# The values of a batch one iteration later, and the output projection in float16 halves

## What was changed

The projection of v moves from the iteration before a batch's attention into it, and most of the product with v moves one iteration later; TensorE's list is cut finer. The product with z reads y from PSUM on VectorE and writes it to SBUF, so ScalarE's copy of y is gone; instead ScalarE makes a float16 high half of the product and VectorE a float16 low half. Wo is scaled by a power of two and split into two float16 halves once, and the output projection is three float16 products in place of one in float32; the scales of v and Wo are taken out in the addition of the residual. The addition of epsilon to the variance passes from GpSimd to VectorE. The second transpose, the router and the expert choice move into the experts' iteration. xT gets a second buffer, y_sb goes from two buffers to one, and the orders on all engines are changed.

```diff
 
-NORM, HEAD, SUM, OUT, EXP = "first norm", "projections", "row sums", "after attention", "experts"
+NORM, HEAD, VAL, SUM, OUT, EXP = "first norm", "q and k", "v", "row sums", "after attention", "experts"
 SLOTS = [
-    [("q", HEAD), ("rowsum", SUM), ("k", HEAD), ("up", EXP)],
-    [("wo", OUT)],
-    [("v0", HEAD), ("v1", HEAD), ("v2", HEAD)],
-    [("x2T", OUT), ("v3", HEAD), ("down", EXP), ("router", OUT), ("xT", NORM)],
+    ("s0", VAL), ("q", HEAD), ("rowsum", SUM), ("x2T", EXP), ("k", HEAD), ("router", EXP), ("y1", OUT),
+    ("s1", VAL), ("v0", VAL), ("y2", OUT), ("v1", VAL),
+    ("s2", VAL), ("up", EXP), ("y3", OUT), ("v2", VAL), ("v3", VAL),
+    ("s3", VAL), ("xT", NORM), ("wo", OUT), ("y0", SUM), ("down", EXP),
 ]
 BANKS = 3
-WEIGHT_PAIRS = ("qk", "v")
-SAME_BANK = {"router": "down"}
+WEIGHT_GROUPS = ("qk", "v", "o")
+SAME_BANK = {"router": "x2T"}
+NO_BANK = {f"{c}{n}" for c in "sy" for n in range(4)}
 
 
 
 Iteration = namedtuple("Iteration", "b parity attends parts first_bank before")
...
+        xT_hi = [sb(f"xT_hi{i}", [P, L], F16) for i in range(2)]
+        xT_lo = [sb(f"xT_lo{i}", [P, L], F16) for i in range(2)]
         qk_parts = sb("qk_parts_sb", [P, 2, 2, QT, L], F16)
         q_stack = [sb(f"q_stack{i}", [P, PAIRS, L], F16) for i in range(2)]
         k_stack = [sb(f"k_stack{i}", [P, PAIRS, L], F16) for i in range(2)]
         v_sb = [sb(f"v_sb{i}", [P, T, H * DV]) for i in range(2)]
         a_sb = [sb(f"a_sb{i}", [P, PAIRS, 2, P + HC]) for i in range(2)]
-        y_sb = [sb(f"y_sb{i}", [P, PAIRS, L]) for i in range(2)]
+        y_sb = sb("y_sb", [P, PAIRS, L])
+        y_hi = sb("y_hi", [P, PAIRS, L], F16)
+        y_lo = sb("y_lo", [P, PAIRS, L], F16)
         rowsum = sb("rowsum", [P, 2 * L])
         sums = sb("sums", [P, T * H])
...
 
-            def inverse_deviation(count, mv, mv_done, var, var_done, rstd, rstd_done):
-
-                reach_apart(pool, mv_done, count, consts_done)
-                pool.tensor_scalar(var[:, :], mv[:, :, 1], LN_EPS, None, ALU.add).then_inc(var_done, 1)
+            def inverse_deviation(count, var, var_done, rstd, rstd_done):
+
                 reach_apart(pool, var_done, count, consts_done)
                 pool.tensor_tensor(rstd[:, :], var[:, :], minus_half[:, :], ALU.pow).then_inc(rstd_done, 1)
...
+                    if p % 2 == 0:
+                        reach(act, pv_done[p // 2], b - 1)
                     nc.scalar.activation(a_sb[par][:, p, :, P:P + HC], ps_s[p % 2][:, :, 0:HC], ACT.Square, bias=1.0,
                                          scale=t_scale[:, 0:1]).then_inc(squared[p], 1)
 
-                def copy_y(g, ahead, side):
-
-                    reach(act, pv_done[g], b + ahead)
-                    if g == 0:
-                        reach(act, unit_done["wo"], b + (ahead - 2))
-                    nc.scalar.activation(y_sb[side][:, 2 * g:2 * g + 2, :], ps_y[:, :, :], ACT.Copy
-                                         ).then_inc(y_copied[g], 1)
+                def high_y(g):
+
+                    reach(act, y_normed[g], b - 1)
+                    reach(act, unit_done["wo"], b - 2)
+                    nc.scalar.activation(y_hi[:, 2 * g:2 * g + 2, :], y_sb[:, 2 * g:2 * g + 2, :], ACT.Copy
+                                         ).then_inc(y_hi_done[g], 1)
 
...
+                    half = i // T
+                    reach(act, unit_done[f"v{i}"], b + 1)
+                    reach(act, pv_done[2 * half + 1], b - 1)
+                    nc.scalar.activation(v_sb[par][:, i % T, half * 512:(half + 1) * 512], ps(f"v{i}")[:, :],
+                                         ACT.Copy).then_inc(v_ready[i], 1)
...
                         last = dve.bn_aggr(mv[:, t, :], bn[:, t, :])
                     last.then_inc(mv_done, 1)
+                    reach_apart(dve, mv_done, done, consts_done)
+                    dve.tensor_scalar(var[:, :], mv[:, :, 1], LN_EPS, None, ALU.add).then_inc(var_done, 1)
 
...
                     reach(dve, z_widened, times(32, b, -1))
-                    reach(dve, y_copied[g], b - 1)
-                    part = y_sb[par][:, 2 * g:2 * g + 2, :]
-                    dve.tensor_tensor(part, z_wide[:, 2 * g:2 * g + 2, :], part, ALU.mult).then_inc(y_normed[g], 1)
-
-                if it.attends:
-                    add_one(0)
+                    reach(dve, pv_done[g], b - 1)
+                    dve.tensor_tensor(y_sb[:, 2 * g:2 * g + 2, :], ps_y[:, :, :], z_wide[:, 2 * g:2 * g + 2, :],
+                                      ALU.mult).then_inc(y_normed[g], 1)
+
+                def low_y(g):
+
+                    reach(dve, y_hi_done[g], b - 1)
+                    reach(dve, unit_done["wo"], b - 2)
+                    dve.tensor_tensor(y_lo[:, 2 * g:2 * g + 2, :], y_sb[:, 2 * g:2 * g + 2, :],
+                                      y_hi[:, 2 * g:2 * g + 2, :], ALU.subtract).then_inc(y_split[g], 1)
+
+                if b == -2:
...
+                    maxima(0)
+                if EXP in it.parts:
+                    reach(dve, unit_done["x2T"], b - 3)
+                    norm(x1, mv2, rstd2, rstd2_done, xn2, xn2_done, b - 2)
                 if b == -1:
                     maxima(1)
+                if HEAD in it.parts:
+                    low_part("q", 0)
+                if isinstance(b, int) and b == 0:
+                    maxima(2)
+                if it.attends:
+                    add_one(0)
+                    add_one(1)
+                if OUT in it.parts:
+                    normalise(0)
+                if b == -1:
+                    scale_weights(1)
+                if EXP in it.parts:
+                    if isinstance(b, int) and b == 3:
+                        dve.wait_ge(rest_loaded, 16 * 6)
+                    reach(dve, unit_done["router"], b - 2)
+                    dve.tensor_tensor(scores[:, :], ps("router")[0:1, L:L + E], br_sb[:, :], ALU.add).then_inc(scored, 1)
+                    reach_apart(dve, scored, b - 2, consts_done)
+                    dve.max(best[:, :], scores[:, :]).then_inc(best_done, 1)
+                    reach_apart(dve, best_done, b - 2, consts_done)
+                    dve.max_index(best_at[:, :], best[:, :], scores[:, :]).then_inc(chosen, 1)
+                if isinstance(b, int) and b == 0:
+                    scale_weights(2)
+                if it.attends:
+                    add_keys(0)
+                if OUT in it.parts:
+                    low_y(0)
+                    normalise(1)
                 if NORM in it.parts:
                     reach(dve, x_loaded[par], times(8, b, 4 - par))
                     reach(dve, xn_done, b + 2)
-                    moments(x_in[par], bn1, bn1_done, mv1, mv1_done, b + 3)
-                if HEAD in it.parts:
-                    low_part("q", 0)
-                if b == -1:
-                    scale_weights(1)
-                if OUT in it.parts:
-                    normalise(0)
-                    normalise(1)
-                    normalise(2)
-                    normalise(3)
+                    moments(x_in[par], bn1, bn1_done, mv1, mv1_done, var1, var1_done, b + 3)
+                if it.attends:
+                    add_one(2)
+                if b == -2:
+                    scale_weights(0)
                 if HEAD in it.parts:
                     low_part("k", 1)
-                if it.attends:
-                    add_one(1)
-                if b == -2:
-                    maxima(0)
+                if OUT in it.parts:
+                    low_y(1)
+                if b == -1:
+                    finish_scales(1)
+                if OUT in it.parts:
+                    normalise(2)
+                if isinstance(b, int) and b == 0:
+                    finish_scales(2)
+                if it.attends:
+                    add_one(3)
+                if b == -1:
+                    split_weights("v")
+                if it.attends:
+                    add_one(4)
                 if SUM in it.parts:
                     reach(dve, sums_loaded, times(32, b, 0))
                     reach(dve, z_done, b - 1)
...
                     reach(dve, denom_done, b + 0)
                     reach(dve, z_out, times(16, b, -1))
                     dve.reciprocal(z[:, :], denom[:, :]).then_inc(z_done, 1)
-                if it.attends:
-                    add_one(2)
-                    add_one(3)
-                    add_keys(0)
-                if b == -1:
-                    finish_scales(1)
+                if OUT in it.parts:
+                    normalise(3)
+                if NORM in it.parts:
+                    reach(dve, unit_done["xT"], b + 2)
+                    norm(x_in[par], mv1, rstd1, rstd1_done, xn, xn_done, b + 3)
+                if isinstance(b, int) and b == 1:
+                    split_weights("o")
+                if OUT in it.parts:
+                    low_y(2)
+                    low_y(3)
+                if b == -2:
+                    finish_scales(0)
```

(131 more changed lines are left out.)

202 lines of the change are left out of this document (95 added, 107 removed).

## The program it belongs to

```python
def reference(x, Wq, Wk, Wv, Wo, Wr, br, W1, b1, W2, b2):   # x: (32, 256, 128)
    h = layernorm(x)
    q, k = heads(h @ Wq), heads(h @ Wk)        # 16 heads of 16 features
    v = heads(h @ Wv)                          # 16 heads of 64 values
    qf, kf = taylor_exp(q), taylor_exp(k)      # [1, x/d^(1/4), vec(x x^T)/sqrt(2d)]
    A = tril(qf @ kf.T)
    z = 1 / (sum(qf * cumsum(kf)) + 1e-12)
    x = x + merge((A @ v) * z) @ Wo            # Wo: (1024, 128)
    h = layernorm(x)
    idx = top_k(h[:, 0, :] @ Wr + br, 2)       # two experts for a whole batch, of eight
    o = gelu(h @ W1[idx] + b1[idx]) @ W2[idx] + b2[idx]
    return x + sum(o, over the two experts) / 2
```

## Where the time went without the edit

| | before |
|---|---|
| median of three runs | 691.49 us |
| profiled execution, own time | 691.15 us |
| its span | 689.1 us |
| PE busy | 653.2 us (95%) |
| DVE busy | 553.6 us (80%) |
| ACT busy | 466.3 us (68%) |
| POOL busy | 374.3 us (54%) |
| mean granted TensorE clock | 0.985 of full |

### Its profile

The page is one execution under the profiler, slowest core; times in us unless marked ns, Lnnn a source line. Parts: engine busy times, 40 slices in busy tenths (PEclk is TensorE's granted clock), DMA queues, the critical chain, the costliest instruction groups (busy, mean ns, idle before and its releaser), DMA issues.

```text
span 689.1 us, 18121 instructions
## 1 busy us (share of the span) xinstructions
PE 653.2 (95%) x5958; PEld 435.2 (63%) x5958; DVE 553.6 (80%) x1279; ACT 466.3 (68%) x739; POOL 374.3 (54%) x651
## 2 busy tenths in 40 slices
PE   3889999999999999999999999999999999999954
PEld 1446676667666666666666666666666766766653
DVE  7578888888888888888888888888888888887721
ACT  1787867777666777767678676766867776677400
POOL 1354756565655656555555555565556565556621
PEclk9999999999999999999999999999999999999976
DMA  3497645455654545566455556645556565544330
GB/s 106 142 244 199 177 137 137 137 161 163 175 160 141 138 129 166 158 169 171 134 138 136 160 157 166 174 140 137 135 153 161 162 177 146 142 129 120 79 78 15
DMA packets 89388, 100.77 MB, mean 146 GB/s; under 512 B 16146, under 2 KB 76818, under 8 KB 85266
## 3 DMA queue, kind: packets, MB, share of 16 engines
q1 hardware_dynamic: 89362, 100.44, 53.5%
HBM read 78.39 MB, written 21.50 MB: 145 GB/s over the span
## 4 chain that ended last, share of the span: by engine, by line
PE 90%; DVE 3%; DMA 2%; POOL 1%; issue 1%; POOLq 1%; ACT 1%; SPq 0%; ACTq 0%; DVEq 0%
PE ps_y L827 25%; PE ps_m L883 18%; PE ps_m L873 13%; PE ps_m L840 8%; PE ps_m L863 7%; PE ps_s L807 6%; PE ps_m L904 4%; PE ps_m L913 4%; PE ps_s L810 2%; PE ps_m L891 2%; PE ps_m L850 2%; DMA k_stack<-qk_parts 1%; PE ps_m L897 1%; DMA qk_parts<-qk_parts_sb 1%; POOLq L434 1%
## 5 line engine op out<-in xcount | busy, mean ns | idle before, releaser
L426 POOL TENSOR_SCALAR_AFFINE_SELECT a_sb<-a_sb 128x512 f32<-128x512 f32 x256 | 201.8, 795 | 173.8 <-DVE a_sb L640 173.8
L482 ACT ACTIVATE a_sb<-ps_s,t_scale 128x768 f32<-128x768 f32 x256 | 216.4, 899 | 98.2 <-PE ps_s L810 97.1
L640 DVE TENSOR_SCALAR a_sb<-a_sb 128x768 f32<-128x768 f32 x256 | 176.5, 701 | 31.5 <-ACT a_sb L482 31.3
L827 PE MATMUL ps_y<-a_sb,v_sb 128*64 128x256 f32 (+1 forms) x2048 | 194.7, 332 | 0.5 <-ACT y_sb L490 0.5
L827 PEld LDWEIGHTS ps_y<-a_sb,v_sb 128*64 128x64 f32 x2048 | 127.1, 136 | 57.6 <-issue 20.8
L883 PE MATMUL ps_m<-wo_sb,y_sb 128*128 128x128 f32 x1024 | 124.9, 281 | 0.0
L883 PEld LDWEIGHTS ps_m<-wo_sb,y_sb 128*128 128x128 f32 x1024 | 119.1, 195 | 5.5 <-issue 5.3
L646 DVE TENSOR_TENSOR a_sb<-a_sb 128x512 f32<-128x512 f32 x128 | 101.6, 794 | 0.4 <-POOL a_sb L426 0.4
L504 ACT ACTIVATE v_sb<-ps_m,v_scale 128x512 f32<-128x512 f32 x128 | 85.6, 688 | 12.9 <-PE ps_m L873 8.4
L677 DVE TENSOR_TENSOR y_sb<-z_wide,y_sb 128x512 f32<-128x512 f32 x128 | 80.3, 688 | 1.9 <-DMA z_wide<-inverse_sums 1.9
L490 ACT ACTIVATE y_sb<-ps_y 128x512 f32<-128x512 f32 x128 | 76.4, 597 | 4.8 <-PE ps_y L827 4.7
(11 more groups left out here) (75 smaller groups left out, 787.5 us busy)
## 6 DMA issues: line engine op xcount, KB each, us to landing
z_wide<-inverse_sums SPq DMA_DIRECT2D x64, 512.0 KB, 6.2
qk_parts<-qk_parts_sb SPq DMA_DIRECT2D x64, 256.0 KB, 2.2
q_stack<-qk_parts SPq DMA_DIRECT2D x64, 256.0 KB, 3.1
k_stack<-qk_parts SPq DMA_DIRECT2D x64, 256.0 KB, 3.3
x_in<-in_L_attn_hidden_states SPq DMA_DIRECT2D x32, 128.0 KB, 2.2
x_res<-in_L_attn_hidden_states SPq DMA_DIRECT2D x32, 128.0 KB, 2.2
out<-y_out SPq DMA_DIRECT2D x32, 128.0 KB, 1.8
w_sb<-in_L_ffn_W SPq DMA_DIRECT2D x2, 512.0 KB
```

The costliest lines, as they stand in the source:

```text
L426: pool.affine_select(out=blocks, in_=blocks, compare_op=ALU.is_ge, fill=0.0, base=0, pattern=[[0, 2], [0, 2], [1, P]], channel_multiplier= ...
L482: nc.scalar.activation(a_sb[par][:, p, :, P:P + HC], ps_s[p % 2][:, :, 0:HC], ACT.Square, bias=1.0, scale=t_scale[:, 0:1]).then_inc(square ...
L640: dve.tensor_scalar(part, part, 1.0, None, ALU.add).then_inc(one_added[p], 1)
L827: last = pe.matmul(ps_y[i * DV:(i + 1) * DV, p % 2, 0:cols[1] - cols[0]], v_sb[side][:, t, h * DV:(h + 1) * DV], a_sb[side][:, p, i, cols[ ...
```

## Measured

The edit cost 1.3% of the run time.

| | before | changed |
|---|---|---|
| median | 691.65 us (4 runs, 691.16 to 694.6) | 700.47 us (4 runs, 698.59 to 703.33) |
| profiled execution, own time | 691.15 us | 703.33 us |
| its span | 689.1 us | 701.6 us |

The ratio is 1.0134, with a 95% interval of 1.0112 to 1.0155: the changed kernel is 1.3% slower. Its profiled execution is the longest of its four, so the 12.5 us between the two spans are some 3 us more than the 8.8 us between the medians.

The account below looks back on a forecast made before the run. It took TensorE to bound the kernel before and VectorE after, at 20.3 us a batch instead of 20.0: over 32 batches 10 us more than 691.5, filling and draining equal. It predicted 701 us, range 676 to 717.

Parts of the forecast that it names:

- TensorE bounds the kernel before, and VectorE would bound it after, at 20.3 us a batch: Steady batches: TensorE busy all of 100 us before; afterwards VectorE's 20.2 to 20.5 us a batch exceeds TensorE's 19.4.
- The larger term of new work: VectorE, steady batch: four subtractions for the low half of y, 2.5 us a batch, from 0.69 us for one similar.
- the two additions for the variance: VectorE, steady batch: two additions newly put on it, about 0.3 us with the wait behind each.
- the base they were put on: VectorE's existing work of 17.1 us a batch, to which 2.5 and 0.3 were added, giving 19.9 us.
- the strongest way to the other side: VectorE's additions of one avoid GpSimd's masks, saving 1.2 us; TensorE bounds at 19.4 us, kernel 672 us; faster 0.34.
- TensorE's work falls from 20.0 to 19.1 or 19.4 us: TensorE, steady batch: the float32 output projection, 3.9 us, gives way to float16 products, leaving 19.1 to 19.4 us.
- The new output projection: TensorE, each batch: 48 float16 products of 128 columns at 0.06 to 0.07 us, 2.9 to 3.3 us in all.
- nothing else on TensorE was to change: TensorE, steady batch: only the output projection's replacement was counted, 3.9 us out and 2.9 to 3.3 us in.
- Filling and draining stay equal: Partly filled iterations around the steady batches: left equal, so no time was added for them.

## Looking back

### Why the time was right and its path was not

The forecast was 701 us, and the median is 700.47. That they agree is luck. The forecast put 10 us on the steady batches, at 20.3 us each instead of 20.0, and nothing on filling and draining. In the profiled executions the 26 batches in the middle took 7.8 us less, and start and end together 20.3 us more. So the main cause that the changed kernel is slower is its longer start and end, the end above all: there TensorE has 12.8 us more to do than before. Start means here the time up to the norm of the sixth batch (VectorE's subtraction that makes its xT_lo), end the time behind that of the last one.

**TensorE bounds the kernel before, and VectorE would bound it after, at 20.3 us a batch.** The first half holds: 100 us busy in 100. The second failed. A batch takes 19.61 us, mostly, and TensorE is busy 98 to 99 us in 100. With the float16 halves taken out of the changed kernel again, VectorE had 12.7 us less to do in 100 and TensorE 0.9 us more in a batch, and the batch took 20.50 us instead of 19.61: it follows TensorE. The larger term of new work was right (a low half of y takes 0.67 to 0.69 us, forecast 0.69); the two additions for the variance take 0.5 us, forecast 0.3. What failed is the base they were put on: VectorE is busy 17.9 us a batch, forecast 19.9, since the 17.1 us of old work shrank. Most of that is additions to a_sb, which meet GpSimd's masks less and in another order. The mean addition of one went from 701 to 560 ns, that of keys from 794 to 685, together 1.6 us a batch. The prediction named this as the strongest way to the other side, and this part of it came true; the 672 us that it gave for that case did not. The Trainium skill, "SBUF — State Buffer", section "Who interferes with whom", says that a VectorE operation in a two-port mode shuts GpSimd out or is shut out by it, and that one with a single SBUF input outside such a mode does not. The trace agrees: the product with z from PSUM takes 0.68 us beside a mask, an addition of one 0.95 when the mask began 0.10 us ahead of it, 0.56 clear of it, and 0.55 when the addition began first. In the old order the halves do make TensorE wait for VectorE: the kernel before with the halves alone takes 21.16 us a batch and 737.36 us in all, TensorE waiting 1.9 us a batch. VectorE is busy 87.6 us in 100 there, so this is results that come late and not a full engine.

**TensorE's work falls from 20.0 to 19.1 or 19.4 us** (its own terms give 19.0 at the lower end). The new output projection was forecast with 2.9 to 3.3 us and takes 2.8: its 48 products start 0.055 to 0.06 us apart. The step that is off is that nothing else on TensorE was to change: the rest of TensorE's list grew by 0.5 to 0.6 us a batch. With the halves taken out the changed kernel takes 20.50 us a batch, 0.49 more than before for the same work. Each change from products over the whole array to ones over a part of it costs about 0.09 us, and the finer list has eight of them a batch instead of six. Another 0.1 us is the first product of a float32 run behind such a part, and 0.2 stand at the router's product, 0.32 us instead of 0.13.

**Filling and draining stay equal.** Both were put at nothing, without a reason. This failed, and it is what makes the changed kernel slower: start and end grew by 8.6 and 11.7 us, and the 26 steady batches between them gave back only 7.8. The two come from different parts of the change, as one profiled execution of each kernel shows:

| | start | end |
|---|---|---|
| before | 90.2 us | 78.7 us |
| all of the change but the halves | 91.1 us | 88.5 us |
| the halves alone | 98.0 us | 81.4 us |
| all of the change | 98.8 us, and 95.2 in a kernel that is the same up to there | 90.4 us |

*The end, +11.7 us,* is the new order's: it makes 9.9 us of it without the halves. v and the values stand later in the pipeline, so that when the last batch has been normed, TensorE has 72.2 us of work left instead of 59.4, with as much idle time as before. Most of the growth is products with v, 25.6 us against 14.5. The clock does not make it: the mean granted clock of the end is 0.87 before, 0.90 in the changed kernel and 0.94 in the one without the halves. Some 8 us of work less stand at the start, but there TensorE was not what everything waited for, so nothing is saved. Giving the last values four PSUM banks in place of one, so that they need not wait for the product with z, left the time at 700.48 us. The products with v then ran in one piece and others behind them waited instead, so the one bank alone is not the cause.

*The start, +5 to 8.6 us,* comes with the halves: without them it is 0.9 us. The largest piece of it, 3.4 us, stands in the iteration in which Wo is scaled, with 18.08 us from mark to mark against 14.69 without the halves. TensorE waits there 3.0 us for the scaling, while VectorE works at it and at two additions of one. The waits of the changed kernel's TensorE, 15 to 40 us:

```profile
PE ps_s L846 <- DMA k_stack<-qk_parts: 4.4, 2, 2.5
PE ps_m L903 <- DVE xn L686: 4.1, 1, 4.1
PE ps_y L985 <- DVE w_diag L597: 1.6, 1, 1.6
PE ps_y L981 <- DVE w_absmax L584: 1.4, 1, 1.4
```

But idle time is not what the iteration lost. From one transpose of x to the next, TensorE is idle for 5.5 us in it, and for 5.6 us without the halves, where it waits for other things. Its busy time is 11.8 us against 8.8. The products are slower: those of v, first in the changed kernel and then in the one without the halves, start 0.42 us apart and 0.21.

```profile
30.90 0.63 PE L927 MATMUL ps_m<-w_lo,xT_hi 128*128 128x512 f16 x1
31.32 0.63 PE L927 MATMUL ps_m<-w_hi,xT_lo 128*128 128x512 f16 x1
...
27.25 0.38 PE L903 MATMUL ps_m<-w_lo,xT_hi 128*128 128x512 f16 x1
27.46 0.38 PE L903 MATMUL ps_m<-w_hi,xT_lo 128*128 128x512 f16 x1
```

These are the two levels of TensorE's clock, half and full. With the halves the clock rises at 35.4 us, behind the waits for the scaling; without them it rises at 27.0 us, ahead of v's products. The mean granted clock of this stretch does not show it (0.91 with the halves and 0.83 without, 20 to 60 us), since time ahead of the first entry in the clock's record counts as full. So what this iteration lost is products at the lower clock. Whether the scaling of Wo is what keeps the clock low is not shown. In the next iteration VectorE splits Wo for 2.0 us, and it takes 16.58 us against 14.93. Two other ideas brought nothing that could be seen: v of batch 0 projected one iteration earlier (701.48 us) and q's halves stored ahead of the row sums (699.18 us, its interval overlapping the changed kernel's; the queue's wait only moved to another place).

*The steady part gave back less than 26 times 0.40 us,* 7.8 instead of 10.4, because some batches take up to 20.4 us. In these the first product with z waits for the DMA of z (0.66 us in the batch of 342 us), and TensorE's next values wait for it (0.87 us). In another execution, of a kernel that is the same there, such waits of TensorE between 110 and 600 us sum to 9.5 us instead of 3.7, and 26 batches take 517.5 us instead of 512.5. The kernel before has no such batch: ScalarE's copy took y out of PSUM without z.

What stays open: which single piece of the new order makes the end long was argued from the work that is left there, not taken apart. What holds the clock low at the start, and whether the start would be as short as before with the clock full, was not tested. Nor was another place for the halves in the old order. The 3 us by which the start differs between two executions stand at one wait for the DMA of z: VectorE's product with z waits 2.85 us for it in the one and 1.04 in the other, and TensorE 3.4 and 0.3 us behind it.

### What to carry to other kernels

A sum per batch is half a forecast: a change that moves work to a later stage of a software pipeline lengthens the end, and shortens the start only if the engine that loses the work was what the start waited for. Read from the trace how many of each product are left after the last load, and multiply. When an engine is near its limit, split its busy time into what it works and what it waits at a shared port: a new order can change that part by more than the new work adds, and the same new work can be a gain of 0.9 us a batch in one order and a loss of 1.2 in the other. Where a start is longer, compare the distance between like products too, and not the waits alone.

### What the runs showed of the hardware

- Float16 products of 128 columns with a new weight tile each start 0.055 to 0.06 us apart at the full clock, though a weight load of this form takes 0.098 us on the profile's page: the loads overlap the products. The changed kernel's timeline:

```profile
451.34 0.22 PE L938 MATMUL ps_m<-wo_hi,y_hi 128*128 128x128 f16 x1
451.39 0.22 PE L938 MATMUL ps_m<-wo_lo,y_hi 128*128 128x128 f16 x1
451.45 0.22 PE L938 MATMUL ps_m<-wo_hi,y_lo 128*128 128x128 f16 x1
```

  The Trainium skill, "TensorE: Matmul & The Clock Gate", section "Wait — 56ns, not 53.3ns?", has 55.6 ns from start to start for products of 128 columns at the full clock; the trace agrees.
- A change from whole-array to part-array products costs TensorE 0.09 to 0.10 us: from a float16 product of 512 columns to the next it is 0.22 us, to a product over 64 rows 0.31.
- An addition of one to 128x768 float32 in SBUF takes 0.56 us clear of GpSimd, 0.95 when its mask began 0.10 us earlier, and 0.55 when the addition began first and the mask behind it; a product with one operand in PSUM takes 0.68 us beside the same mask.
- At the start the profile's granted clock can read 1.00 while TensorE runs at half speed: from 30 to 35 us of the changed kernel its row says 1.00, and products of 512 columns start 0.43 us apart, against 0.22 from 35.5 us on.
